# Front of a two-layer sandwich kernel: masking on two engines, tile statistics on ScalarE, other fillers, one norm on VectorE

## The chip, the cores and the metric

One Trainium2 chip, all 8 cores in two dies of four. Each core runs the same program for one tile of 128 output tokens and reads the whole sequence of 512 tokens for it; no core talks to another. The metric is the device time of the slowest core in microseconds. The engines of a core are TensorE (PE; PEld is its weight load), VectorE (DVE), ScalarE (ACT), GpSimd (POOL) and SyncE (SP, which issues nearly all DMAs).

## The reference, cut to what matters

```
x = x + layernorm( layernorm(x) @ (weight * block_mask).T )      # "mix"; block_mask: a 32x32 block is kept if its mask sum is > 0
x = x + layernorm( ffn0( layernorm(x) ) )                        # 512 -> 1376 -> 512, silu(gate) * up, biases
x = x + layernorm( attention( layernorm(x) ) )                   # one head of 128
x = x + layernorm( ffn1( layernorm(x) ) )                        # ternary weights, int8 steps
```

x is (2, 512, 512) in float32. The layer norms have no gain and no bias, and eps is 1e-5.

## The kernel before, in words

A core holds its 512 tokens as four tiles of 128 tokens (`t` = 0 to 3), its own tile first. Matrices are multiplied in split precision: every float32 operand is kept as a rounded part (`_hi`, a cast on ScalarE) and the rest (`_lo`, a subtraction on VectorE or GpSimd), and three products hi*hi, hi*lo and lo*hi are summed in PSUM. Each engine's queue is an order written out by hand, and semaphores join them.

The front is what comes ahead of the first FFN. SyncE loads tiles 0 and 1 of x, the mask in four chunks of 128 input features (`k`), the mix weight in four chunks, tiles 2 and 3 of x, and then the FFN weights. `centre(t)` (L878) takes the statistics of a tile on VectorE and gives ScalarE the negative mean; `norm_in("in0", t)` (L577) on ScalarE only centres the tile. The missing division is made good in the norm behind the mix by `eps_mix` (L901). TensorE transposes the tile (`transpose_tile`, L1179), ScalarE casts it (`xT_high`, L526) and VectorE takes the rest (`xT_low`, L854). For the mask VectorE sums each row's blocks (`sum_blocks`, L859), TensorE sums over the rows of a block with a matrix of ones (`spread_blocks`, L1191), VectorE makes 0 or 1 of it (`keep_blocks`, L865), and GpSimd multiplies the weight by it (`mask_chunk`, L464). The masked chunk is split by `mix_high` on ScalarE (L593) and `mix_low` on VectorE (L871). TensorE then multiplies tiles 0 and 1 (`mix_chunk_high`, `mix_chunk_low`), 24 matmuls of 512 columns, transposes tiles 2 and 3, and multiplies those (`mix_tokens_high`, 16 matmuls; `mix_tokens_low`, 4 for each tile).

While TensorE is at tiles 2 and 3, tiles 0 and 1 go through two norms: the result's statistics and its root on GpSimd (`root`, L420), the residual, the statistics and root of `in1`, the scaled tile on ScalarE (`norm_in`), its transposition, `xT_high` and `xT_low`. Only then can `gate_up(0)`, the first unit of the first FFN, begin (L1238, its first matmuls at L1172). GpSimd's queue in this stretch is root(mix 0), root(mix 1), gate_low(0), root(in1 0), up_low(0), root(in1 1), gate_low(1) (L487 to L493); `gate_low(0)` and `up_low(0)` wait for `gu_high(0)`, the cast of the first FFN weights on ScalarE (L530, L607). From `gate_up(0)` on the order isn't touched by the change, apart from one small VectorE instruction. `keep_warm(n)` (L1186) issues n matmuls of 128x128 zeros whose result nobody reads.

## Time and profile before

| | us |
|---|---|
| median of 3 runs | 179.68 |
| the three runs | 193.73, 177.84, 179.68 |
| the profiled execution | 178.44 |
| its span on the slowest core (core 2) | 176.6 |
| spans of the eight cores | 174.5 to 176.6 |
| TensorE busy, of the span | 161.1 (91%) |
| VectorE | 129.0 (73%) |
| ScalarE | 88.1 (50%) |
| GpSimd | 61.9 (35%) |

The span runs from the first to the last instruction of a core; the execution's own time is 1.8 us more. The profile page of this kernel is taken on core 2, and the trace has all eight cores. A timeline row reads: start, duration, engine, line, operation, output<-input, shape, count, and in brackets how long the engine had been idle and what released it. The granted clock of 1.00 is 2.4 GHz on TensorE, 0.50 is 1.2 GHz.

### The profile page before, as it was taken

What the parts mean: (1) busy time and instruction counts of PE and PEld (TensorE: products, weight loads), DVE (VectorE), ACT (ScalarE), POOL (GpSimd) and SP (SyncE); (2) the same over time, 40 slices, a digit from 0 to 9 for tenths busy, and PEclk for the clock granted to TensorE, in tenths of its full rate; (3) what the DMA queues carried; (4) which work ended last, traced back from release to release, by engine and by line L of the source; (5) the groups of instructions that cost most, each with busy time, mean ns of one, the idle gap of its engine ahead of it and who ended that gap; (6) DMA issues with size and microseconds to landing.
All of it is one profiled execution on the core that took longest, in us unless ns stands there. A gap on an engine that the chain in (4) does not pass through costs nothing.

```text
span 176.6 us, 2899 instructions; the slowest of 8 cores (174.5 to 176.6 us)
## 1 busy us (share of the span) xinstructions
PE 161.1 (91%) x1017; PEld 139.9 (79%) x1017; DVE 129.0 (73%) x261; ACT 88.1 (50%) x156; POOL 61.9 (35%) x66
## 2 busy tenths in 40 slices
PE   7739999999999999999999999999999999998810
PEld 7637876998999888888888999998798878777710
DVE  0568598885877546287897657297998798999693
ACT  3604467547655563255584425123767974733410
POOL 2019059761344847073472335122213611000001
PEclk9985899999999999999999999999999999999995
DMA  5896778413176300999978631200000241000001
GB/s 153 150 294 174 293 203 289 132 60 119 23 242 189 146 0 0 289 236 344 330 244 254 256 133 32 89 4 2 0 0 0 90 153 59 0 0 4 0 0 61
DMA packets 9519, 22.29 MB, mean 126 GB/s; under 512 B 1568, under 2 KB 1952, under 8 KB 9504
## 3 DMA queue, kind: packets, MB, share of 16 engines
q1 hardware_dynamic: 9360, 22.04, 41.0%
q8 instruction: 8, 0.13, 0.3%
q10 hardware_dynamic: 144, 0.07, 0.1%
q14 instruction: 7, 0.06, 0.1%
HBM read 21.84 MB, written 0.26 MB: 125 GB/s over the span
## 4 chain that ended last, share of the span: by engine, by line
PE 69%; issue 16%; DMA 5%; DVE 5%; ACT 2%; SPq 1%; POOLq 0%; POOL 0%; DVEq 0%
PE ring L1176 13%; PE ring L1173 13%; PE ring L1172 13%; PE acc L1164 5%; PE acc L1165 5%; PE acc L1166 5%; DMA raw_gu<-mask_dram 5%; PE acc L1211 3%; PE acc L1183 2%; PE acc L1228 2%; PE ring L1189 1%; PE acc L1218 1%; DVE stats L758 1%; ACT y L584 1%; PE acc L1176 1%
## 5 line engine op out<-in xcount | busy, mean ns | idle before, releaser
L430 POOL TENSOR_TENSOR wgu_lo<-raw_gu,wgu_hi 128x512 fp32r<-128x512 f32 x18 | 29.4, 1633 | 35.8 <-ACT wgu_hi L534 35.8
L1173 PE MATMUL ring<-xT_hi,wgu_lo 128*128 128x256 f32 (+1 forms) x120 | 35.6, 318 | 0.0
L1172 PE MATMUL ring<-xT_hi,wgu_hi 128*128 128x256 f32 (+1 forms) x120 | 35.6, 318 | 0.0
L424 POOL TENSOR_TENSOR rstd<-var_eps,minus_half 128x1 f32<-128x1 f32 x19 | 11.0, 579 | 55.0 <-DVE var_eps L765 28.6
L534 ACT CAST wgu_hi<-raw_gu 128x1024 fp32r<-128x1024 f32 x21 | 21.9, 1048 | 5.2 <-DMA raw_gu<-ffn_gu_dram 5.2
L1172 PEld LDWEIGHTS ring<-xT_hi,wgu_hi 128*128 128x128 f32 x120 | 22.8, 190 | 2.1 <-ACT xT_hi L528 0.2
L1173 PEld LDWEIGHTS ring<-xT_hi,wgu_lo 128*128 128x128 f32 x120 | 22.8, 190 | 1.9
L1176 PE MATMUL ring<-xT_lo,wgu_hi 128*128 128x256 f32 (+1 forms) x120 | 23.5, 318 | 0.0
L848 DVE TENSOR_TENSOR wd_lo<-raw_d,wd_hi 128x512 fp32r<-128x512 f32 x16 | 22.6, 1416 | 0.3 <-ACT wd_hi L539 0.3
L562 ACT CAST g_hi<-prod 128x256 fp32r<-128x256 f32 (+2 forms) x17 | 8.0, 470 | 29.2 <-DVE prod L911 29.2
L828 DVE TENSOR_TENSOR wgu_lo<-raw_gu,wgu_hi 128x512 fp32r<-128x512 f32 x18 | 15.6, 869 | 9.2 <-ACT wgu_hi L534 9.2
L1176 PEld LDWEIGHTS ring<-xT_lo,wgu_hi 128*128 128x128 f32 x120 | 18.5, 190 | 1.6
L1164 PE MATMUL acc<-wd_hi,g_hi 128*128 128x512 f32 x40 | 15.8, 396 | 0.0
L1165 PE MATMUL acc<-wd_lo,g_hi 128*128 128x512 f32 x40 | 15.7, 392 | 0.0
L1166 PE MATMUL acc<-wd_hi,g_lo 128*128 128x512 f32 x40 | 15.6, 389 | 0.0
L911 DVE SCALAR_TENSOR_TENSOR prod<-ring,bu,sil 128x256 f32<-128x256 f32 (+1 forms) x17 | 9.5, 557 | 7.6 <-issue 4.1
L552 ACT ACTIVATE sil<-ring,bg 128x256 f32<-128x256 f32 (+1 forms) x17 | 9.1, 536 | 10.7 <-PE ring L1176 10.7
L920 DVE TENSOR_TENSOR g_lo<-prod,g_hi 128x256 fp32r<-128x256 f32 (+2 forms) x17 | 8.7, 511 | 7.2 <-ACT g_hi L562 7.2
L758 DVE BATCH_NORM_STATS2 stats<-x 128x6 f32<-128x512 f32 x12 | 8.2, 686 | 4.5 <-DMA x<-x_in_dram 4.4
L539 ACT CAST wd_hi<-raw_d 128x512 fp32r<-128x512 f32 x18 | 11.0, 614 | 0.3 <-DMA raw_d<-ffn_d_dram 0.3
L1402 PE MATMUL ring<-wgu_hi,xT_hi 128*128 128x512 f32 (+1 forms) x24 | 9.1, 383 | 0.0
L1403 PE MATMUL ring<-wgu_lo,xT_hi 128*128 128x512 f32 (+1 forms) x24 | 8.8, 373 | 0.0
(207 smaller groups left out, 341.5 us busy)
## 6 DMA issues: line engine op xcount, KB each, us to landing
raw_gu<-ffn_gu_dram SPq DMA_DIRECT2D x22, 512.0 KB, 5.1
raw_d<-ffn_d_dram SPq DMA_DIRECT2D x22, 256.0 KB, 5.3
x<-x_in_dram SPq DMA_DIRECT2D x4, 256.0 KB, 6.0
raw_gu<-mask_dram SPq DMA_DIRECT2D x4, 256.0 KB, 8.2
raw_gu<-w_mix_dram SPq DMA_DIRECT2D x4, 256.0 KB, 8.4
raw_gu<-w_qkv_dram SPq DMA_DIRECT2D x1, 768.0 KB, 4.3
bo<-b_o_dram SPq DMA_DIRECT2D x1, 256.0 KB, 3.0
raw_gu<-w_o_dram SPq DMA_DIRECT2D x1, 256.0 KB, 4.6
```

The costliest lines, as they stand in the source:

```text
L424: G.tensor_tensor(rstd[:, e:e + 1], var_eps[:, e:e + 1], minus_half[:], ALU.pow).then_inc(rstd_ready, 1)
L430: G.tensor_tensor(lo[:, 0].rearrange("p k m -> p (k m)"), raw_gu[:, r, 0:KC * P], f32(hi[:, 0].rearrange("p k m -> p (k m)")), ALU.subtrac ...
L534: S.copy(gu_parts(g)[0].rearrange("p a k m -> p (a k m)"), raw_gu[:, r]).then_inc(gu_hi_ready, 1)
L539: S.copy(down_parts(g)[0], raw_d[:, g % NR]).then_inc(d_hi_ready, 1)
L828: V.tensor_tensor(lo[:, 1].rearrange("p k m -> p (k m)"), raw_gu[:, r, KC * P:], f32(hi[:, 1].rearrange("p k m -> p (k m)")), ALU.subtract ...
L848: V.tensor_tensor(lo, raw_d[:, g % NR], f32(hi), ALU.subtract).then_inc(d_lo_ready, 1)
L1164: nc.tensor.matmul(dst, w_hi, m_hi, start=first, stop=False)
L1165: nc.tensor.matmul(dst, w_hi, m_lo, start=False, stop=False)
L1166: ins = nc.tensor.matmul(dst, w_lo, m_hi, start=False, stop=last)
L1172: nc.tensor.matmul(dst, w[0], m[0], start=start and q == 0, stop=False)
L1173: nc.tensor.matmul(dst, w[late], m[1 - late], start=False, stop=False)
L1176: ins = nc.tensor.matmul(dst, w[1 - late], m[late], start=False, stop=stop and q == len(terms) - 1)
```

## The change

- GpSimd masks chunks 0 and 2, VectorE masks chunks 1 and 3; `masked` becomes one semaphore for each chunk.
- Tiles 2 and 3 have no `centre` on VectorE any more. ScalarE sums the tile with the accumulator of an Identity (`sum_x`), scales the sum to a negative mean, centres the tile (`centre_x`), and later squares it with the accumulator (`square_x`), which gives VectorE `eps_mix` of tiles 2 and 3.
- Both `xT_low` of tiles 0 and 1 stand ahead of the mask sums on VectorE, `keep_blocks(0)` stands ahead of the fourth sum, and `eps_mix` of tiles 0 and 1 ahead of `keep_blocks(1)`.
- Fillers: 12, 12, 12, 12 become 8, 32, 26, 20.
- The mix of tiles 0 and 1 ends with all of tile 0 ahead of tile 1, where it went chunk by chunk.
- The norm `in1` of tile 1 moves from ScalarE (with `in_shift` on VectorE) to VectorE alone, behind one `xT_low`.

The new semaphores and three small buffers are left out of the diff.

```diff
--- before.py
+++ after.py
@@ -26,7 +26,7 @@
-WARM_UP, WARM_START, WARM_IN1, WARM_PROB, WARM_NORMS, WARM_FFN1 = 40, 12, 10, 8, 42, 4
+WARM_UP, WARM_T, WARM_SUMS, WARM_KEEP, WARM_MASK, WARM_IN1, WARM_PROB, WARM_NORMS, WARM_FFN1 = 40, 8, 32, 26, 20, 10, 8, 42, 4
@@ -64,13 +64,13 @@
-NORMS = ([("in0", t) for t in range(TT)]
+NORMS = ([("in0", t) for t in range(2)]
          + [norm for t0, t1 in HALVES for name in ("mix", "in1") for norm in ((name, t0), (name, t1 - 1))]
-SCALED = [*(("in0", t) for t in range(TT)), *(("in1", t) for t in range(TT)), ("in2", 0), ("in2", 1), ("in2", 2)]
+SCALED = [("in0", 0), ("in0", 1), ("in1", 0), ("in1", 2), ("in1", 3), ("in2", 0), ("in2", 1), ("in2", 2)]
@@ -98,7 +98,7 @@
-    return e + 1 - TT
+    return e + 1 - 2
...
@@ -355,7 +360,8 @@
                 if g < 2:
-                    sp.wait_ge(masked, 2 * g + 2)
+                    sp.wait_ge(masked[2 * g], 1)
+                    sp.wait_ge(masked[2 * g + 1], 1)
                 elif g < NR:
@@ -467,7 +473,7 @@
                                 stage[:, k].rearrange("p (b c) -> p b c", c=BLK),
-                                keep[:, k].unsqueeze(2).broadcast_to([P, D // BLK, BLK]), ALU.mult).then_inc(masked, 1)
+                                keep[:, k].unsqueeze(2).broadcast_to([P, D // BLK, BLK]), ALU.mult).then_inc(masked[k], 1)
@@ -482,8 +488,8 @@
                 G.memset(ones_blk[b * BLK:(b + 1) * BLK, b * BLK:(b + 1) * BLK], 1.0).then_inc(ones_set, 1)
-            for k in range(KC):
-                mask_chunk(k)
+            mask_chunk(0)
+            mask_chunk(2)
             root("mix", 0)
@@ -591,8 +597,28 @@
             def mix_high(k):
-                act.wait_ge(masked, k + 1)
+                act.wait_ge(masked[k], 1)
                 S.copy(chunk(wide_hi, k), masked_w[:, k]).then_inc(mix_hi_ready, 1)
+
+            def sum_x(t):
+
+                act.wait_ge(x_loaded[t], 16)
+                S.activation(y[:, t], x[:, t], ACT.Identity, accum_out=x_sum[:, t - 2:t - 1]).then_inc(x_sum_ready, 1)
+                act.wait_ge(x_sum_ready, t - 1)
+                S.activation(x_shift[:, t - 2:t - 1], x_sum[:, t - 2:t - 1], ACT.Identity,
+                             scale=-1.0 / D).then_inc(x_shift_ready, 1)
+
+            def centre_x(t):
+
+                act.wait_ge(x_shift_ready, t - 1)
+                act.wait_ge(y_ready, T_IN0 + t)
+                S.activation(y[:, t], x[:, t], ACT.Identity, bias=x_shift[:, t - 2:t - 1]).then_inc(y_ready, 1)
+
+            def square_x(t):
+
+                act.wait_ge(y_ready, T_IN0 + t + 1)
+                S.activation(sil[:, t - 2], y[:, t], ACT.Square,
+                             accum_out=x_square[:, t - 2:t - 1]).then_inc(x_square_ready, 1)
@@ -600,16 +626,18 @@
                 mix_high(k)
-            norm_in("in0", 2, T_IN0)
-            norm_in("in0", 3, T_IN0)
+            for t in (2, 3):
+                sum_x(t)
+                centre_x(t)
             xT_high(T_IN0, 2, ring[:, 2])
             xT_high(T_IN0, 3, ring[:, 3])
+            square_x(2)
+            square_x(3)
             gu_high(0)
...
             xT_high(T_IN1, 0, acc[:, 0])
-            norm_in("in1", 1, T_IN1)
             d_high(1)
@@ -806,7 +834,7 @@
                 if name == "mix":
-                    dve.wait_ge(eps_mix_ready, 1)
+                    dve.wait_ge(eps_mix_ready, 1 + t // 2)
                 norm(name, t, acc[:, t], meanwhile, eps_mix[:, t:t + 1] if name == "mix" else EPS)
@@ -862,6 +890,14 @@
+            def mask_chunk(k):
+
+                dve.wait_ge(keep_ready, k // 2 + 1)
+                dve.wait_ge(mix_loaded[k], 16)
+                V.tensor_tensor(masked_w[:, k].rearrange("p (b c) -> p b c", c=BLK),
+                                stage[:, k].rearrange("p (b c) -> p b c", c=BLK),
+                                keep[:, k].unsqueeze(2).broadcast_to([P, D // BLK, BLK]), ALU.mult).then_inc(masked[k], 1)
+
             def keep_blocks(h):
@@ -883,22 +919,23 @@
             centre(1)
-            for h in range(2):
-                for k in range(*HALVES[h]):
-                    sum_blocks(k)
+            xT_low(T_IN0, 0, ring[:, 0])
+            xT_low(T_IN0, 1, ring[:, 1])
+            sum_blocks(0)
+            sum_blocks(1)
+            sum_blocks(2)
             keep_blocks(0)
-            xT_low(T_IN0, 0, ring[:, 0])
+            sum_blocks(3)
+            dve.wait_ge(aggr_done, 2)
+            e = NORM["in0", 0]
+            V.tensor_scalar(eps_mix[:, 0:2], mv[:, e:e + 2, 1], EPS, EPS, ALU.add, ALU.mult).then_inc(eps_mix_ready, 1)
             keep_blocks(1)
-            xT_low(T_IN0, 1, ring[:, 1])
+            mask_chunk(1)
             mix_low(0)
             mix_low(1)
-            centre(2)
+            mask_chunk(3)
             mix_low(2)
-            centre(3)
             mix_low(3)
-            dve.wait_ge(aggr_done, TT)
-            e = NORM["in0", 0]
-            V.tensor_scalar(eps_mix[:], mv[:, e:e + TT, 1], EPS, EPS, ALU.add, ALU.mult).then_inc(eps_mix_ready, 1)
@@ -933,10 +970,12 @@
             xT_low(T_IN0, 2, ring[:, 2])
-            in_shift("in1", 1)
+            norm_in("in1", 1, T_IN1)
             xT_low(T_IN0, 3, ring[:, 3])
...
             own_shift("mix")
+            dve.wait_ge(x_square_ready, 2)
+            V.tensor_scalar(eps_mix[:, 2:4], x_square[:], EPS / D, EPS * EPS, ALU.mult, ALU.add).then_inc(eps_mix_ready, 1)
             xT_low(T_IN1, 1, acc[:, 1])
@@ -1202,23 +1241,21 @@
-            def mix_chunk_high(k):
+            def mix_chunk_high(k, t):
                 pe.wait_ge(mix_hi_ready, k + 1)
-                for t in range(2):
-                    wait_xT(T_IN0, t + 1)
-                    for x_part in (xT_hi, xT_lo):
-                        nc.tensor.matmul(acc[:, t], x_part[:, k, tok(t)], chunk(wide_hi, k),
-                                         start=k == 0 and x_part is xT_hi, stop=False)
-
-            def mix_chunk_low(k):
+                wait_xT(T_IN0, t + 1)
+                for x_part in (xT_hi, xT_lo):
+                    nc.tensor.matmul(acc[:, t], x_part[:, k, tok(t)], chunk(wide_hi, k),
+                                     start=k == 0 and x_part is xT_hi, stop=False)
+
+            def mix_chunk_low(k, t):
                 pe.wait_ge(mix_lo_ready[k], 1)
-                for t in range(2):
-                    ins = nc.tensor.matmul(acc[:, t], xT_hi[:, k, tok(t)], chunk(wide_lo, k), start=False,
-                                           stop=k == KC - 1)
-                    if k == KC - 1:
-                        ins.then_inc(acc_ready, 1)
+                ins = nc.tensor.matmul(acc[:, t], xT_hi[:, k, tok(t)], chunk(wide_lo, k), start=False,
+                                       stop=k == KC - 1)
+                if k == KC - 1:
+                    ins.then_inc(acc_ready, 1)
@@ -1271,22 +1308,26 @@
             transpose_tile(T_IN0, 0, ring[:, 0])
-            keep_warm(WARM_START, ring[:, 2])
+            keep_warm(WARM_T, ring[:, 2])
             transpose_tile(T_IN0, 1, ring[:, 1])
-            keep_warm(WARM_START, ring[:, 2])
+            keep_warm(WARM_SUMS, ring[:, 2])
             pe.wait_ge(ones_set, 1 + P // BLK)
             spread_blocks(0)
-            keep_warm(WARM_START, ring[:, 2])
+            keep_warm(WARM_KEEP, ring[:, 2])
             spread_blocks(1)
-            keep_warm(WARM_START, ring[:, 2])
-            mix_chunk_high(0)
-            mix_chunk_high(1)
-            mix_chunk_low(0)
-            mix_chunk_high(2)
-            mix_chunk_low(1)
-            mix_chunk_high(3)
-            mix_chunk_low(2)
-            mix_chunk_low(3)
+            keep_warm(WARM_MASK, ring[:, 2])
+            for k in range(2):
+                for t in range(2):
+                    mix_chunk_high(k, t)
+            for k in range(2):
+                for t in range(2):
+                    mix_chunk_low(k, t)
+            for t in range(2):
+                mix_chunk_high(2, t)
+            for t in range(2):
+                mix_chunk_high(3, t)
+                mix_chunk_low(2, t)
+                mix_chunk_low(3, t)
             transpose_tile(T_IN0, 2, ring[:, 2])
```

## Rows read from the trace of the kernel before

**Rows 1.** cores view: span of a core, mean granted TensorE clock

```profile
core 1: 174.5 us, clock 0.983
...
core 2: 176.6 us, clock 0.969
```

**Rows 2.** timeline of core 2, first gate matmul: start, duration, engine, line, tiles

```profile
31.46 0.29 PE L1172 MATMUL ring<-xT_hi,wgu_hi 128*128 128x256 f32 x1
```

**Rows 3.** timeline of core 1, the same matmul

```profile
29.46 0.29 PE L1172 MATMUL ring<-xT_hi,wgu_hi 128*128 128x256 f32 x1
```

**Rows 4.** windows of core 2: PE busy, granted clock, DMA share, GB/s

```profile
16.00:18.00 2.00, 2.00 (x6) 0.50 0.62 170
```

**Rows 5.** timeline of core 2, VectorE: second keep_blocks

```profile
13.27 0.19 DVE L868 TENSOR_SCALAR keep<-acc 128x32 f32<-128x32 f32 x1
```

**Rows 6.** timeline of core 2, ScalarE and VectorE: last wide_hi cast, first statistics of acc

```profile
17.72 0.62 ACT L595 CAST wide_hi<-raw_gu 128x512 fp32r<-128x512 f32 x1 [0.84 <-POOL raw_gu L468]
...
22.19 0.70 DVE L758 BATCH_NORM_STATS2 stats<-acc 128x6 f32<-128x512 f32 x1 [2.12 <-PE acc L1218]
```

**Rows 7.** lines L468 and L873 of core 2: min/median/max ns, first and last start

```profile
L468 POOL TENSOR_TENSOR raw_gu<-raw_gu,keep x4: 1046/1272/1497, 12.7 to 16.2; 128x512 f32<-128x512 f32 x4
...
L873 DVE TENSOR_TENSOR wide_lo<-raw_gu,wide_hi x4: 680/777/1319, 14.5 to 19.3; 128x512 fp32r<-128x512 f32 x4
```

**Rows 8.** timeline of core 0, GpSimd: masks three and four

```profile
15.72 2.06 POOL L468 TENSOR_TENSOR raw_gu<-raw_gu,keep 128x512 f32<-128x512 f32 x2 [1.31 <-DMA raw_gu<-w_mix_dram]
```

**Rows 9.** ScalarE groups by shape: busy us, mean ns, idle before

```profile
L584 ACT ACTIVATE y<-x,neg_mr 128x512 f32<-128x512 f32 x4 | 2.9, 721 | 1.4 <-DVE neg_mr L780 1.4
...
L681 ACT ACTIVATION_READ_ACCUMULATOR prob<-acc,neg_max 128x1 f32 x2 | 0.4, 194 | 0.0
...
L534 ACT CAST wgu_hi<-raw_gu 128x1024 fp32r<-128x1024 f32 x21 | 21.9, 1048 | 5.2 <-DMA raw_gu<-ffn_gu_dram 5.2
```

**Rows 10.** timeline of core 2, ScalarE and GpSimd: first w_hi casts, w_lo, two roots

```profile
23.81 2.01 ACT L534 CAST wgu_hi<-raw_gu 128x1024 fp32r<-128x1024 f32 x2
...
25.02 1.29 POOL L430 TENSOR_TENSOR wgu_lo<-raw_gu,wgu_hi 128x512 fp32r<-128x512 f32 x1
...
26.30 0.55 POOL L424 TENSOR_TENSOR rstd<-var_eps,minus_half 128x1 f32<-128x1 f32 x1
...
28.18 0.55 POOL L424 TENSOR_TENSOR rstd<-var_eps,minus_half 128x1 f32<-128x1 f32 x1
```

**Rows 11.** line L773 of core 2: a tile's norm on VectorE

```profile
L773 DVE TENSOR_SCALAR y<-x,mv,rstd x1: 548/548/548, 130.3 to 130.3; 128x512 f32<-128x512 f32 x1
```

**Rows 12.** timeline of core 2, ScalarE and TensorE: second tile's norm, mix matmuls, fillers, transposes

```profile
29.17 0.82 ACT L584 ACTIVATE y<-x,neg_mr,rstd 128x512 f32<-128x512 f32 x1
...
23.58 0.47 PE L1228 MATMUL acc<-wide_hi,xT_hi 128*128 128x512 f32 x1 [0.33 <-ACT xT_hi L528]
...
27.30 0.73 PE L1189 MATMUL ring<-idle 128*128 128x128 bf16 x10
...
27.99 0.66 PE L1183 MATMUL acc<-ident,y 128*128 128x128 f32 x4
```

**Rows 13.** ScalarE groups by shape: table load and Sign

```profile
L589 ACT ACT_TABLE_LOAD x1 | 1.3, 1283 | 1.2 <-PEq L1508 1.2
...
L735 ACT ACTIVATE sil<-prod 128x256 bf16<-128x256 f32 x5 | 2.1, 417 | 6.8 <-DVE prod L1109 6.6
```

**Rows 14.** timelines of cores 1 and 6, TensorE: spread_blocks(0) and its idle before

```profile
10.94 0.38 PE L1194 MATMUL acc<-blk_rows,ones_blk 128*128 128x32 f32 x2 [1.74 <-DVE blk_rows L862]
...
10.79 0.38 PE L1194 MATMUL acc<-blk_rows,ones_blk 128*128 128x32 f32 x2 [1.85 <-DVE blk_rows L862]
```

**Rows 15.** windows after it, of core 6 twice and of core 1

```profile
12.00:13.00 1.00, 1.00 (x11) 0.50 0.95 215
...
14.00:16.00 2.00, 2.00 (x8) 0.84 0.80 251
...
12.00:13.00 1.00, 0.91 (x14) 1.00 1.25 184
```

11 lines of the change are left out of this document (8 added, 3 removed).

## The prediction

> **What bounds the kernel now.** I read the page first: TensorE is busy for 91% of the span, and no other engine is near it. The chain of waits shows where TensorE doesn't set the pace: it begins with the DMA of the mask, goes through the mask sums, fillers and the mix, and then through the norms to the first gate matmul, and from there it is almost all matmuls. So I asked the cores view and the timeline for one thing: when does that gate matmul start, and what follows it? On core 2 it starts at 31.46 in a span of 176.6, on core 1 at 29.46 in 174.5 [rows 1 to 3]. The rest is 145.1 and 145.0. The remainder does not depend on the core, and so **span = start of gate_up(0) + 145.1**. Every microsecond won or lost in the front arrives at the end, and the slowest core counts. All of the change lies in the front.
>
> Why is core 2 late by 2.0? Its granted clock is 0.50 from 16 to 18 us [rows 4], the lower level (1.2 GHz), while core 1's mean clock is higher over the whole run [rows 1]. The last wide_hi cast is at 17.72, but the first statistics of the mix result wait until 22.19, 2.12 of it for a matmul [rows 6]. So before, the slow cores wait for TensorE in the mix. The question is what becomes late once that is mended.
>
> **The change part by part.** I call A the time at which ScalarE has ended its four mix_high casts. Before, on core 2, that is 17.72 + 0.62 = 18.34 [rows 6].
>
> *Masking on two engines.* Keep for the second half is there at 13.27 + 0.19 = 13.46 [rows 5]. I leave it there: the third sum no longer stands behind the fourth, but mask and fillers around it land when they do. Then VectorE's queue is mask 1, low 0, low 1, mask 3. The nearest row for a mask on VectorE is mix_low, also 128x512 with two SBUF inputs: 0.68 when alone, 1.32 at most [rows 7]. GpSimd's mask takes 1.05 alone and 1.50 at most [rows 7], and the long ones are those that run beside the other engine. I take 0.68 three times and 1.32 once, for the one beside mask 2: 3.36, with 0.15 for hand-overs 17.0, and the cast of 0.62 gives A = 17.6, 0.7 earlier than before. The ends: never contended 16.9; always contended, or a late weight (core 0's third mask waited 1.31 for its weight until 15.72 [rows 8]), 18.3, the value of before. That is much less than the 2 masks of 1.27 that leave GpSimd.
> The Trainium skill (GPSIMD Engine Reference, Specifications) says that GpSimd shares its SBUF interfaces with VectorE and contends with VectorE instructions that have two SBUF inputs. By that rule both sides of the split masking are slow whenever they meet, and A stays at 18.3; the trace agrees as far as the spread 0.68 to 1.32 goes.
>
> *VectorE cleared.* Two centres (statistics, aggregate, shift), about 1.0 each, leave the way of mix_low 2 and 3; both xT_low go into the wait for the mask. mix_low(3) is then ready at about 18.3 where it started at 19.3 before [rows 7].
>
> *Fillers.* 86 in place of 48 in these four places, at about 0.07 (10 took 0.73 [rows 12]), 2.7 more in all. They fill waits: after the 32 TensorE rests about 1 us where it rested 1.74 to 1.85 before [rows 14]. On core 6, after the idle of 1.85, the clock is 0.50 from 12 to 13 and back to 0.84 on average from 14 to 16 [rows 15]; on core 1, after 1.74, it is 1.00. So I expect the early fall to be gone on most cores, and the mix to take 24 matmuls at 0.23 (16 later ones took from 23.58 to 27.30 [rows 12]) from about 14.3, where the second keep, made at 13.46 at the latest, and the last 20 fillers, with the clock up, leave TensorE: tile 0 is done at about 19.0 and tile 1 at 19.9. Taken alone this is 3 us for core 2 and 1 us for core 1. Fillers that outlast their wait delay the matmuls by a few tenths, which is not the end of the chain as the next part shows.
>
> *ScalarE takes the statistics.* This is the part that costs. Behind A, ScalarE's queue is, by the centring, the accumulator read and a shift of about the read's length [rows 9]: sum 0.72 + read 0.19, shift 0.20, centre 0.72, and the same for tile 3: 3.66, and five dependent hand-overs of 0.04: **A + 3.85**. The transposition of tile 3 takes 0.66 [rows 12], its cast, like the last in rows 6, 0.62: **A + 5.1**. Two squares, 0.91 each: **A + 6.9**. Then gu_high(0), 1.05: **A + 8.0 = 25.6**. Before it ended at 23.81 + 1.06 = 24.87 on core 2, and TensorE's low clock had hidden some of it; on core 1 all of this is 2 us earlier.
> What is queued behind it is GpSimd: gate_low(0) stands ahead of root(in1 0) and up_low(0) ahead of root(in1 1). From the end of gu_high(0) to the end of root(in1 1) it is 28.18 + 0.55 - 24.87 = 3.86 [rows 10]. GpSimd does nothing but work in this stretch, and so it can't catch up: the second root ends at **A + 11.85 = 29.45**. The statistics are there long before; it is the weights' cast that is late now.
>
> *The second tile's norm on VectorE.* Root to scaled tile: 0.03 + 0.55 [rows 11] in place of 28.73 to 29.99 [rows 10, 12], a gain of 0.7. From the scaled tile to the gate matmul it was 31.46 - 29.99 = 1.47; now xT_low of tile 2 or 3 stands behind the norm on VectorE, and the four mix_tokens_low(3) wait for it: 0.65 for it and 1.0 for them, 1.65. Together **A + 14.05 = 31.65**.
>
> *Small things at nothing.* Two eps_mix instructions in place of one (0.16), and the other order at the end of the mix: covered by waits for TensorE. The FFN loads are released about 1 to 2 us earlier; nobody waits for them, as gu_high(0) stands behind the statistics. If that cover were gone they would still be early.
>
> **The sum:** 31.65 - 31.46 = +0.2 for core 2, and about +2 for core 1, as all cores are now tied to ScalarE and no more to their clock. Span 31.65 + 145.1 = 176.75, and with the 1.84 around the span (178.44 - 176.6) **178.6 us**. That is 1.1 under the median shown of 179.68, of which a good part is that this profiled execution was itself under the median.
>
> **Rivals.**
> 1. *A new idle of TensorE lets the clock fall (slower).* The 16 matmuls of tiles 2 and 3 start at A + 4.5, when tile 3 is transposed, and with the ten fillers take 3.72 + 0.73: they end at A + 8.95. The transposition of in1 tile 0 needs root(in1 0), 26.30 + 0.55 - 24.87 = 1.98 behind gu_high(0), then shift 0.25 and norm 0.85: A + 11.1. That is an idle of 2.1, where the trace of before had none: its fillers ended as this tile came. It decides from about 1.8: after 1.74 the clock held, after 1.85 it fell [rows 14, 15]. For it: 2.1 is above both. Against it: my idle is a difference of two long sums, good to half a microsecond. Price: core 6 was low for about 3 us and core 2 for longer [rows 4, 15]; the matmuls in it take twice as long, less half a microsecond of slack: 1.2 to 2.8. **179.8 to 181.4**, say 180.3.
> 2. *ScalarE isn't late, the mended mix comes through (faster).* If the statistics cost less than said, or gu_high(0) ends at 23.6 or earlier, GpSimd isn't late and every core looks like core 1 with 0.2 to 0.7 off: gate at 29.3, span 174.4, **176.2**. For it: core 1 shows that this front can do 29.46. Against it: the sum of ScalarE's steps [rows 9] would have to be 2 us too long, in 8.
> 3. *The squares switch the function table.* One load takes 1.28 [rows 13]; there and back is 2.57 ahead of gu_high(0), and the time is **181.2**. Against it: Sign runs between two Silus without a load [rows 13]. The Trainium skill (ScalarE: Activation LUTs, What ACT_TABLE_LOAD costs) puts a drain of about 1.38 us behind each load; by that page's figures it would be an estimated 5.3 us and 183.9.
>
> **How the numbers follow.** Forecast 0.45, rival 1 0.27, rival 2 0.22, rival 3 0.04, others 0.02. A alone moves the forecast from 177.9 (A = 16.9) to 179.3 (A = 18.3). The range reaches into rivals 1 and 2 on both sides: 175.9 to 181.0. About 2% is what a measurement of this kernel tells from no change, 3.6 us. Only the best of rival 2 is faster by that, measured against a median that stood above the profiled time: 0.11. Rival 3 and the far end of rival 1 are slower by that: 0.07. Within it: 0.82.
>
> **What would show it.** In the changed trace: ScalarE busy without a gap from its last wide_hi to the second gu_high; gu_high(0) ending at 25 to 26; GpSimd's gate_low(0) released by it and not by VectorE; root(in1 1) ending near 29.4; gate matmuls at 31 to 32 on all eight cores, with less spread than the 2.0 of before; granted clock 1.00 from 12 to 25; span minus gate start still 145.1. It is wrong if gu_high(0) ends before 24, if the clock falls between 28 and 32, or if the remainder behind the gate start changes.

## The result and the profile after

The changed kernel takes **181.38 us** at the median of 4 runs (181.02 to 181.90), the kernel before 179.53 beside it: a ratio of **1.0145 [1.010, 1.0189]**. One of the four executions of the kernel before took 193.73 in a slow state, which any kernel can fall into; it counts in the 179.53, while the ratios and the times of the experiments leave such executions out. The forecast was 178.6 and its range ended at 181.0. Run once more (e12), the ratio was 1.0089 [1.0056, 1.0122]. The change makes the kernel slower by about 1%, less than the 2% that a single comparison was said to tell, but on the same side both times.

The cores view gives each core's span and mean granted clock; the fastest and the slowest core are shown:

```profile
core 1: 176.7 us, clock 0.990
...
core 4: 178.5 us, clock 0.986
```

No core is as fast as core 1 was before (174.5, [rows 1]), and the slowest is 1.9 above the 176.6 of before, although the clock no longer falls in the front: in core 4's windows of the mix and of the second norms it is 1.00, where core 2 had 0.50 from 16 to 18 [rows 4]. The columns are the window, its length, TensorE busy (matmuls), granted clock, DMA share and GB/s.

```profile
12.00:20.00 8.00, 6.43 (x44) 1.00 0.79 234
26.00:34.00 8.00, 5.89 (x38) 1.00 0.54 203
```

ScalarE's timeline on core 4, the slowest, from its last masked chunk to the first in1 tile:

```profile
17.25 0.62 ACT L601 CAST wide_hi<-raw_gu 128x512 fp32r<-128x512 f32 x1 [0.89 <-POOL raw_gu L474]
18.40 0.62 ACT L601 CAST wide_hi<-raw_gu 128x512 fp32r<-128x512 f32 x1 [0.53 <-DVE raw_gu L897]
...
21.52 0.72 ACT L615 ACTIVATE y<-x,x_shift 128x512 f32<-128x512 f32 x1
22.15 0.56 ACT L534 CAST xT_hi<-ring 128x512 fp32r<-128x512 f32 x1
22.99 0.59 ACT L534 CAST xT_hi<-ring 128x512 fp32r<-128x512 f32 x1 [0.28 <-PE ring L1222]
23.47 0.64 ACT L620 ACTIVATE sil<-y 128x512 f32<-128x512 f32 x1
...
24.10 0.62 ACT L620 ACTIVATE sil<-y 128x512 f32<-128x512 f32 x1
24.62 0.19 ACT L620 ACTIVATION_READ_ACCUMULATOR sil<-y 128x1 f32 x1
24.71 1.99 ACT L540 CAST wgu_hi<-raw_gu 128x1024 fp32r<-128x1024 f32 x2
27.90 0.81 ACT L590 ACTIVATE y<-x,neg_mr,rstd 128x512 f32<-128x512 f32 x1 [1.20 <-DVE neg_mr L814]
```

A is 18.40 + 0.62 = 19.02. The squares (L620, 23.47 to 24.81) stand between the last xT_high and the first FFN weights (L540), and GpSimd waits for these, as its timeline on the same core shows:

```profile
15.71 1.51 POOL L474 TENSOR_TENSOR raw_gu<-raw_gu,keep 128x512 f32<-128x512 f32 x1 [2.12 <-DMA raw_gu<-w_mix_dram]
...
25.82 1.29 POOL L436 TENSOR_TENSOR wgu_lo<-raw_gu,wgu_hi 128x512 fp32r<-128x512 f32 x1 [2.53 <-ACT wgu_hi L540]
27.07 0.55 POOL L430 TENSOR_TENSOR rstd<-var_eps,minus_half 128x1 f32<-128x1 f32 x1
27.59 1.27 POOL L446 TENSOR_TENSOR wgu_lo<-raw_gu,wgu_hi 128x512 fp32r<-128x512 f32 x1
28.95 0.55 POOL L430 TENSOR_TENSOR rstd<-var_eps,minus_half 128x1 f32<-128x1 f32 x1
29.47 1.29 POOL L436 TENSOR_TENSOR wgu_lo<-raw_gu,wgu_hi 128x512 fp32r<-128x512 f32 x1
...
32.15 1.29 POOL L453 TENSOR_TENSOR wd_lo<-raw_d,wd_hi 128x512 fp32r<-128x512 f32 x1
```

VectorE on core 4. The first row is mask 1, the second mask 3, the rest begins with the shift of in1 tile 0:

```profile
15.01 0.69 DVE L897 TENSOR_TENSOR raw_gu<-raw_gu,keep 128x512 f32<-128x512 f32 x1 [1.86 <-DMA raw_gu<-w_mix_dram]
...
17.69 0.68 DVE L897 TENSOR_TENSOR raw_gu<-raw_gu,keep 128x512 f32<-128x512 f32 x1
...
27.65 0.21 DVE L814 TENSOR_SCALAR neg_mr<-mv,rstd 128x1 f32<-128x1 f32 x1 [2.54 <-POOL rstd L430]
27.78 0.68 DVE L786 BATCH_NORM_STATS2 stats<-x 128x6 f32<-128x512 f32 x1
...
28.72 0.15 DVE L793 TENSOR_SCALAR var_eps<-mv 128x1 f32<-128x1 f32 x1
28.79 0.68 DVE L884 TENSOR_TENSOR xT_lo<-ring,xT_hi 128x512 fp32r<-128x512 f32 x1
29.54 1.50 DVE L801 TENSOR_SCALAR y<-x,mv,rstd 128x512 f32<-128x512 f32 x1
...
32.28 1.17 DVE L978 TENSOR_SCALAR eps_mix<-x_square 128x2 f32<-128x2 f32 x1
33.37 0.68 DVE L884 TENSOR_TENSOR xT_lo<-acc,xT_hi 128x512 fp32r<-128x512 f32 x1
```

Two rows are far longer than their kind: the norm took 1.50, where that instruction took 0.55 before [rows 11], and eps_mix, 128x2 elements, 1.17, where 0.16 was expected. Each began just behind a GpSimd instruction of 1.29 (29.47 and 32.15) and ended at or shortly behind its end (30.76 against 31.04; 33.44 against 33.45). What hangs on both is in TensorE's timeline:

```profile
28.77 0.65 PE L1222 MATMUL acc<-ident,y 128*128 128x128 f32 x4 [1.46 <-ACT y L590]
...
32.73 0.28 PE L1211 MATMUL ring<-xT_hi,wgu_hi 128*128 128x256 f32 x1
...
34.11 0.74 PE L1215 MATMUL ring<-xT_lo,wgu_hi 128*128 128x256 f32 x4 [0.27 <-DVE xT_lo L884]
```

The gate matmul starts at 32.73 = A + 13.71. The xT_lo matmuls of the first unit (L1215) start 1.38 behind it and wait for VectorE. Before, on core 2, they started 0.97 behind its gate start of 31.46 and waited for nothing:

```profile
32.43 0.64 PE L1176 MATMUL ring<-xT_lo,wgu_hi 128*128 128x256 f32 x4
```

On seven cores of the changed kernel the gate starts A + 13.70 to 13.72, on core 3 A + 13.88; before it was A + 11.52 to 13.18, the larger values on cores whose clock was at 0.50 for longest. The profiled execution is 19.02 + 13.71 + 145.77 + 2.52 = 181.02: A, the way to the gate, the rest of the span, and what lies around the span. The forecast was 17.6 + 14.05 + 145.1 + 1.84.

### The profile page after: what moved, and what is told of

It reads as the page before. It is cut to its first block, busy times and chain, and to the rows that moved or that the text cites. A ratio compares the mean times of both kernels' runs of the same rounds, so it can differ in the third digit from the quotient of the medians.

```text
span 178.1 us, 2981 instructions; the slowest of 8 cores (176.7 to 178.5 us)
## 1 busy us (share of the span) xinstructions
PE 160.6 (90%) x1055; PEld 139.7 (78%) x1055; DVE 131.2 (74%) x258; ACT 90.3 (51%) x165; POOL 58.9 (33%) x64
## 4 chain that ended last, share of the span: by engine, by line
PE 53%; issue 17%; DVE 11%; DMA 6%; ACT 5%; POOL 3%; SPq 2%; POOLq 0%; DVEq 0%
PE ring L1215 11%; PE ring L1212 11%; PE ring L1211 11%; DMA raw_gu<-w_mix_dram 6%; PE acc L1203 5%; PE acc L1204 5%; PE acc L1205 5%; DVE stats L786 3%; POOL rstd L430 2%; PE acc L1222 1%; SPq L393 1%; SPq L395 1%; ACT y L590 1%; DVE y L801 1%; PE acc L1215 1%
## 5 line engine op out<-in xcount | busy, mean ns | idle before, releaser
L1215 PE MATMUL ring<-xT_lo,wgu_hi 128*128 128x256 f32 (+1 forms) x120 | 23.6, 319 | 0.3 <-DVE xT_lo L884 0.3
L856 DVE TENSOR_TENSOR wgu_lo<-raw_gu,wgu_hi 128x512 fp32r<-128x512 f32 x18 | 17.8, 990 | 8.1 <-ACT wgu_hi L540 8.1
L540 ACT CAST wgu_hi<-raw_gu 128x1024 fp32r<-128x1024 f32 x21 | 21.8, 1044 | 2.8 <-DMA raw_gu<-ffn_gu_dram 2.8
L876 DVE TENSOR_TENSOR wd_lo<-raw_d,wd_hi 128x512 fp32r<-128x512 f32 x16 | 20.7, 1300 | 0.0
L1215 PEld LDWEIGHTS ring<-xT_lo,wgu_hi 128*128 128x128 f32 x120 | 18.5, 190 | 2.0 <-DVE xT_lo L884 0.5
L786 DVE BATCH_NORM_STATS2 stats<-x 128x6 f32<-128x512 f32 x10 | 6.9, 687 | 4.8 <-DMA x<-x_in_dram 4.7
L1228 PE MATMUL ring<-idle 128*128 128x128 bf16 x150 | 9.7, 219 | 0.0
L1228 PEld LDWEIGHTS ring<-idle 128*128 128x128 bf16 x150 | 8.9, 99 | 0.6 <-issue 0.5
```

The lines of the kernel that those rows point to most:

```text
L540: S.copy(gu_parts(g)[0].rearrange("p a k m -> p (a k m)"), raw_gu[:, r]).then_inc(gu_hi_ready, 1)
L856: V.tensor_tensor(lo[:, 1].rearrange("p k m -> p (k m)"), raw_gu[:, r, KC * P:], f32(hi[:, 1].rearrange("p k m -> p (k m)")), ALU.subtract ...
L876: V.tensor_tensor(lo, raw_d[:, g % NR], f32(hi), ALU.subtract).then_inc(d_lo_ready, 1)
L1215: ins = nc.tensor.matmul(dst, w[1 - late], m[late], start=False, stop=stop and q == len(terms) - 1)
L1228: nc.tensor.matmul(dst[:, 0:P], idle[:], idle[:], start=True, stop=True)
```

## The experiments

"Gate" is gate start less A, "rest" is span less gate start, both over the eight cores of the profiled execution, in microseconds. "Longest" is the mean of the longest span of every compared execution, "around" the median of device time less that span. The kernel before beside them had a longest span of 176.3 to 177.3 and 1.78 to 1.82 around it. The intervals of many ratios overlap, and the argument rests on gate and rest, which, where the clock held, agree over the eight cores to a few hundredths and a few tenths.

| run | ratio to before | median us | gate | rest | longest | around |
|---|---|---|---|---|---|---|
| changed kernel | 1.0145 [1.0100, 1.0189] | 181.38 | 13.70-13.88 | 145.7-145.9 | 178.8 | 2.61 |
| e12 changed again | 1.0089 [1.0056, 1.0122] | 180.26 | 13.70-13.73 | 145.8-145.9 | 177.9 | 2.35 |
| e1 norm on ScalarE | 1.0054 [1.0022, 1.0086] | 179.37 | 13.21-13.24 | 145.2-145.4 | 177.0 | 2.53 |
| e2 eps_mix later | 1.0050 [1.0018, 1.0082] | 179.81 | 13.70-13.73 | 145.4-145.6 | 177.7 | 2.32 |
| e3 squares later | 1.0019 [0.9987, 1.0052] | 179.09 | 12.49-12.53 | 145.7-146.0 | 176.8 | 2.23 |
| e4 roots first | 0.9970 [0.9935, 1.0006] | 178.07 | 11.20-11.48 | 145.9-146.2 | 176.0 | 2.12 |
| e5 statistics on VectorE | 1.0030 [1.0003, 1.0056] | 179.55 | 13.53-13.56 | 144.9-145.0 | 177.2 | 2.65 |
| e6 all masks on GpSimd | 1.0097 [1.0060, 1.0134] | 180.83 | 13.70-13.72 | 145.8-145.9 | 178.3 | 2.62 |
| e7 old fillers | 1.0101 [1.0046, 1.0157] | 180.75 | 13.72-15.43 | 145.8-146.0 | 179.0 | 1.85 |
| e8 new fillers alone | 0.9971 [0.9938, 1.0003] | 178.45 | 11.51-12.98 | 145.1-145.2 | 176.2 | 2.07 |
| e9 four edits | 0.9998 [0.9967, 1.0030] | 178.63 | 11.52-11.58 | 146.1-146.4 | 176.4 | 2.00 |
| e10 GpSimd waits | 1.0017 [0.9984, 1.0050] | 178.62 | 12.88-12.91 | 145.0-145.2 | 176.6 | 1.83 |
| e11 e5 and e1 | 1.0067 [1.0032, 1.0102] | 179.26 | 13.03-13.08 | 145.4-145.5 | 177.2 | 2.36 |
| e13 e3 and e10 | 0.9974 [0.9944, 1.0004] | 177.72 | 11.68-11.72 | 145.0-145.2 | 175.5 | 2.18 |
| e14 no fillers ahead of in1 | 1.0109 [1.0075, 1.0143] | 179.93 | 13.70-14.54 | 145.0-145.9 | 178.3 | 1.78 |
| e15 e8, ten fillers fewer | 0.9982 [0.9946, 1.0018] | 178.55 | 11.52-13.33 | 145.0-145.2 | 176.9 | 1.78 |
| e16 e13, ten fillers fewer | **0.9943 [0.9905, 0.9981]** | 177.55 | 11.68-11.71 | 145.0-145.4 | 176.1 | 1.78 |

### The norm and eps_mix on VectorE: e1, e2, e10

e1 gives tile 1's norm back to ScalarE (with its shift on VectorE); everything else is the changed kernel.

```diff
             xT_high(T_IN1, 0, acc[:, 0])
+            norm_in("in1", 1, T_IN1)
             d_high(1)
...
-            norm_in("in1", 1, T_IN1)
+            in_shift("in1", 1)
             xT_low(T_IN0, 3, ring[:, 3])
```

> The changed kernel with the in1 norm of tile 1 back on ScalarE (and its in_shift on VectorE). In the changed kernel this norm took 1.51 us on VectorE beside GpSimd's gate_low(1), and the gate matmul starts at A + 13.71 on every core (A: end of the fourth mix_high cast). Theory P (the VectorE instructions that meet GpSimd on SBUF are stretched, and this eats the gain of the moved norm and more): norm ends 0.4 to 0.5 earlier, xT_low of tile 3 no longer stands behind it, gate at A + 13.0 to 13.1, time 0.5 to 0.8 us under the changed kernel. Rival Q (the norm on VectorE is no loss, since mix_tokens_low and GpSimd set the gate anyway): A + 13.7, no change. Rival R (the move is a gain as the prediction had it, 0.7): gate at A + 14.4, slower by 0.7.

The gate comes at A + 13.21, 0.1 past the first theory's range and far from both rivals' numbers, and the rest is 145.3. The move that was to gain 0.7 costs 0.5 at the gate and 0.5 behind it. eps_mix still took 1.05 here.

e2 puts eps_mix behind the xT_low that the first unit waits for.

```diff
             own_shift("mix")
+            xT_low(T_IN1, 1, acc[:, 1])
             dve.wait_ge(x_square_ready, 2)
             V.tensor_scalar(eps_mix[:, 2:4], ...)
-            xT_low(T_IN1, 1, acc[:, 1])
```

> The changed kernel with the new eps_mix instruction of tiles 2 and 3 (1.17 us on VectorE where 0.16 was expected) behind xT_low of in1 tile 1 instead of ahead of it. In the changed kernel span minus gate start is 145.8 to 145.95 on all cores, before 145.1, and the first late block of the gate matmuls starts 1.38 behind the gate start, before 0.97. Theory P: the long eps_mix holds back that xT_low, and TensorE waits for it: with the edit 0.97 again, span minus gate start 145.3 or less, 0.5 to 0.7 us faster than the changed kernel; the eps instruction itself falls to 0.2 when nothing of GpSimd lies beside it, or stays at 1.2 elsewhere. Rival Q (the rest grew for another reason, such as later FFN loads or the statistics of mix tiles 2 and 3): 145.8 stays, time as the changed kernel.

The gate stayed at 13.72, the rest fell by 0.4 and L1215 started 0.95 behind the gate: so 0.4 of the rise of the rest is eps_mix standing ahead of that xT_low. About 0.3 of it stays. In its new place eps_mix took 0.44, and it still stands ahead of the norms of tiles 2 and 3.

e10 keeps VectorE's order, and lets GpSimd's gate_low(1) begin only when the norm is done.

```diff
             root("in1", 1)
+            pool.wait_ge(y_ready, T_IN1 + 2)
             gate_low(1)
```

> The changed kernel with GpSimd's gate_low(1) waiting until the norm of in1 tile 1 on VectorE is done. Theory P (the 1.51 us of that norm are contention with GpSimd's gate_low(1) beside it): the norm takes 0.55 as at L773 before, and the gate comes about 0.9 earlier, A + 12.8; gate_low(1) and up_low(1), which gate_up(1) needs 2.9 us behind the gate, are about 0.6 later, with room. Time 0.8 us under the changed kernel. Rival Q (the instruction takes 1.5 us here for another reason, its operands or its place behind xT_low): 1.5 again, gate at A + 13.7, time the same or slower.

VectorE's timeline on core 0 of e10:

```profile
27.40 0.55 DVE L802 TENSOR_SCALAR y<-x,mv,rstd 128x512 f32<-128x512 f32 x1
...
29.19 0.16 DVE L979 TENSOR_SCALAR eps_mix<-x_square 128x2 f32<-128x2 f32 x1
```

and GpSimd's:

```profile
28.03 1.29 POOL L436 TENSOR_TENSOR wgu_lo<-raw_gu,wgu_hi 128x512 fp32r<-128x512 f32 x1 [0.66 <-DVE y L802]
29.27 1.30 POOL L446 TENSOR_TENSOR wgu_lo<-raw_gu,wgu_hi 128x512 fp32r<-128x512 f32 x1
```

The same two VectorE instructions take 0.55 and 0.16 on all eight cores; here the norm ends before GpSimd starts, and eps_mix begins in the last 0.13 of a GpSimd instruction. So neither the instruction nor its operands are slow: it is the GpSimd instruction that it meets. A wait of 0.66 on GpSimd is paid, and 0.8 at the gate and 0.75 behind it come back.

The traces say how the two meet. In nine executions the norm began beside a GpSimd instruction, 0.07 to 0.57 behind that one's start, and took 0.98 to 1.52; in all 72 cases it ended 0.28 to 0.29 behind GpSimd's end. eps_mix ended 0.02 to 0.03 behind it in all 133 cases, whether it took 0.16 or 1.20. So the end of such an instruction hangs on GpSimd's end and not on its own start. It is the same at the other end of the front: on cores 2, 3 and 6 of the changed kernel the first eps_mix met mask 0 on GpSimd and took 0.94, 0.64 and 0.75 in place of 0.16. The Trainium skill (SBUF — State Buffer, Who interferes with whom) says that VectorE and GpSimd share one pair of ports, that a tensor_scalar can enter a mode that needs it, and that the one issued first then keeps the pair for its whole instruction while the other stands still. The traces agree, with GpSimd the first to begin in every one of these cases. Only where the two began within 0.02 of each other (core 5 of e1, core 2 of e6) did eps_mix keep its 0.16.

### The squares ahead of the weights: e3

```diff
             xT_high(T_IN0, 3, ring[:, 3])
-            square_x(2)
-            square_x(3)
             gu_high(0)
             gu_high(1)
+            square_x(2)
+            square_x(3)
             norm_in("in1", 0, T_IN1)
```

> The changed kernel with both square_x behind gu_high(1) on ScalarE instead of ahead of gu_high(0). Theory P (the gate is tied to ScalarE's queue up to gu_high(0), and through it to GpSimd's gate_low(0), root, up_low(0), root): gu_high(0) ends 1.2 to 1.3 earlier behind A, and the gate with it, A + 12.4 to 12.6; time 1.2 us under the changed kernel. Rival Q (TensorE's mix_tokens of tiles 2 and 3, or VectorE's statistics, come next at once): gate moves by less than 0.5. Rival R (the mix and its statistics bound the gate, the squares are free): no change.

Core 1's ScalarE:

```profile
20.79 0.59 ACT L534 CAST xT_hi<-ring 128x512 fp32r<-128x512 f32 x1 [0.27 <-PE ring L1222]
21.27 2.00 ACT L540 CAST wgu_hi<-raw_gu 128x1024 fp32r<-128x1024 f32 x2
23.16 0.63 ACT L620 ACTIVATE sil<-y 128x512 f32<-128x512 f32 x1
```

The gate starts 1.21 nearer to A, as the first theory had it: the whole of the squares' 1.24 (23.47 to 24.71 in the changed kernel) was on the path, and the two squares now fill the wait of 1.20 ahead of the first in1 norm.

### Whose turn on GpSimd: e4

```diff
             root("mix", 1)
-            gate_low(0)
             root("in1", 0)
-            up_low(0)
             root("in1", 1)
+            gate_low(0)
+            up_low(0)
```

> The changed kernel with both in1 roots ahead of gate_low(0) and up_low(0) in GpSimd's queue. Theory P (the roots were late only as GpSimd's queue waits for gu_high(0)): root(in1 0) moves from about A + 8.05 to A + 5.5, both tiles are normed 2 us or more earlier, and the gate is then held by up_low(0), which ends two 1.28 us instructions behind gu_high(0), or by ScalarE, which is busy up to gu_high(1): gate at A + 11 to A + 12, time 1.5 to 2.5 us under the changed kernel. Rival Q (the gate is held by gate_low(0) and up_low(0) themselves or by TensorE's work at tiles 2 and 3): gate later than A + 12.8, less than 1 us won.

GpSimd and, in the last row, VectorE on core 1 of e4:

```profile
24.22 0.55 POOL L430 TENSOR_TENSOR rstd<-var_eps,minus_half 128x1 f32<-128x1 f32 x1 [1.24 <-DVE var_eps L793]
26.10 0.55 POOL L430 TENSOR_TENSOR rstd<-var_eps,minus_half 128x1 f32<-128x1 f32 x1 [1.33 <-DVE var_eps L793]
26.62 1.27 POOL L436 TENSOR_TENSOR wgu_lo<-raw_gu,wgu_hi 128x512 fp32r<-128x512 f32 x1
...
27.18 1.00 DVE L801 TENSOR_SCALAR y<-x,mv,rstd 128x512 f32<-128x512 f32 x1 [0.55 <-POOL rstd L430]
```

The gate comes 2.2 to 2.5 earlier: that the roots stood behind the weights' work is shown. But they are not free yet: the second waits 1.33 for its own statistics, which stand on VectorE behind the shift of tile 0, and so behind the first root (27.65, 27.78 in the changed kernel). The norm (0.98 to 1.30) and eps_mix (1.18 to 1.20) still meet GpSimd; in the last row the norm ends at 28.18, 0.29 behind GpSimd's end at 27.89.

### Undoing the statistics and the sharing: e5, e6, e11

e5 takes tiles 2 and 3 back to VectorE. With them eps_mix is one instruction again, behind mix_low(3).

```diff
-            for t in (2, 3):
-                sum_x(t)
-                centre_x(t)
+            norm_in("in0", 2, T_IN0)
+            norm_in("in0", 3, T_IN0)
             xT_high(T_IN0, 2, ring[:, 2])
             xT_high(T_IN0, 3, ring[:, 3])
-            square_x(2)
-            square_x(3)
...
             mask_chunk(3)
+            centre(2)
             mix_low(2)
+            centre(3)
             mix_low(3)
```

> The changed kernel with the statistics of tiles 2 and 3 back on VectorE (centre between the mix_low, as before); masking shared, fillers and the in1 norm of tile 1 on VectorE as changed. Theory P (ScalarE's queue sets the gate): without sums, shifts and squares, gu_high(0) ends about A + 5 to A + 5.5 in place of A + 6.75, and the gate comes at A + 12.0 to 12.4; mix_low(3) is 2 us later, which GpSimd's wait hides in part. Time 1.2 us under the changed kernel. Rival Q (the cleared VectorE queue was worth as much as ScalarE's load cost): within 0.4 us of the changed kernel.

Core 4's ScalarE:

```profile
19.30 0.72 ACT L590 ACTIVATE y<-x,neg_mr 128x512 f32<-128x512 f32 x1 [0.39 <-DVE neg_mr L805]
20.91 0.72 ACT L590 ACTIVATE y<-x,neg_mr 128x512 f32<-128x512 f32 x1 [0.89 <-DVE neg_mr L805]
23.42 1.07 ACT L534 CAST xT_hi<-ring 128x512 fp32r<-128x512 f32 x2 [1.79 <-PE ring L1219]
24.38 2.01 ACT L540 CAST wgu_hi<-raw_gu 128x1024 fp32r<-128x1024 f32 x2
```

I had put the gate at 12.0 to 12.4; it came at 13.54. The theory missed, and at the gate the rival was right, though not in the time, which is 0.6% under e12's. Of the 6.5 that ScalarE worked between A and the end of gu_high(0) 3.0 are spared, but it now waits 3.1 there, because the centres, behind mask 3 on VectorE, hold back both tiles and both last mix_low (the first statistics of the mix at A + 3.15 in place of A + 1.3 to 1.75). The gain in time lies in the rest (145.0): with no squares, eps_mix left that place.

e11 undoes e1's part as well, so that sharing, order and fillers remain:

```diff
--- e5_stats_dve
+++ e11_share_only
             xT_high(T_IN1, 0, acc[:, 0])
+            norm_in("in1", 1, T_IN1)
...
-            norm_in("in1", 1, T_IN1)
+            in_shift("in1", 1)
```

> The changed kernel with the statistics of tiles 2 and 3 back on VectorE and the in1 norm of tile 1 back on ScalarE; shared masking, new fillers and new order of the mix are left of the change. Theory P: with the statistics on VectorE the first statistics of the mix come at A + 3.15, and with the norm on ScalarE the gate follows them by 9.3 as before: A + 12.4; with A as in the changed kernel the time is about 178, 1 us or so under before. Rival Q (as before, A + 11.5): 177. Rival R (sharing delays A by contention on most cores): at or above the time of before.

The gate came at 13.03 to 13.08 where 12.4 was expected, and the time, above that of before, is the last rival's, but not by its cause: A was not late (16.65 to 18.27). Against e8 (11.52, all masks on GpSimd) the sharing without the statistics on ScalarE loses 1.5 at the gate, as in e5. What it gains at A, e6 asks:

```diff
-            mask_chunk(0)
-            mask_chunk(2)
+            for k in range(KC):
+                mask_chunk(k)
...
             keep_blocks(1)
-            mask_chunk(1)
             mix_low(0)
             mix_low(1)
-            mask_chunk(3)
```

> The changed kernel with all four masks on GpSimd again. The gate stays at A + 13.7 in every theory; it is A that is asked for. Theory P (two masks beside each other on one SBUF slow both, and the weights land late, so sharing wins less than the two masks of 1.05 to 1.27 us that leave GpSimd): the median of A over the cores rises from 17.7 by 0.5 to 1.0, time 0.5 to 1 us slower than the changed kernel. Rival Q (A is set by the landing of the weights alone): A and time unchanged. Rival R (contention eats it all): A falls, faster.

A rose as the first theory had it: its median is 18.42, against 17.71 and 17.30 in the two profiled executions of the changed kernel. The time did not: the ratio is 1.0097 against 1.0089 (e12), which these runs can't tell apart. Over all profiled executions A is 18.25 on average with all masks on GpSimd (4 executions, 32 cores) and 17.60 with shared masks (14 executions, 112 cores), the slowest of eight 19.11 against 18.65. I estimate from this that sharing is worth about 0.5; no time shows it, and A differs by four times as much between the cores of one execution (17.05 to 19.02 in the changed kernel).

### The fillers: e7, e8, e14, e15

```diff
--- e7_old_fillers (in the changed kernel)
-... WARM_T, WARM_SUMS, WARM_KEEP, WARM_MASK, WARM_IN1 ... = ... 8, 32, 26, 20, 10 ...
+... WARM_T, WARM_SUMS, WARM_KEEP, WARM_MASK, WARM_IN1 ... = ... 12, 12, 12, 12, 10 ...
--- e14_no_warm_in1 (in the changed kernel)
+... 8, 32, 26, 20, 0 ...
--- e8_fillers_alone (in the kernel before; keep_warm(WARM_START, ...) four times)
+ keep_warm(8), keep_warm(32), keep_warm(26), keep_warm(20)
--- e15_fillers_less_10 (in the kernel before)
+ keep_warm(8), keep_warm(32), keep_warm(26), keep_warm(10)
```

> The changed kernel with the fillers 12, 12, 12, 12 as before. Theory P (the fillers do hold the granted clock, but behind ScalarE's queue it is worth little): several cores show 0.50 between 12 and 18 us and their mix ends 1 to 2 us later, while most gates stay within 0.5 of A + 13.7; time 0 to 0.7 us over the changed kernel. Rival Q (the clock still sets the gate of the slowest core): gate of the cores with a low clock at A + 15 or later, time 1.5 us or more over the changed kernel. Rival R (86 fillers stand in the way): faster than the changed kernel.

> The kernel before with the new filler numbers (8, 32, 26, 20) and nothing else of the change. Theory P (the early fall of the clock made the slow cores slow, and the fillers mend it): no core shows 0.50 between 12 and 18 us, the gates of all cores come within 0.7 of core 1's 29.46 of before, and the kernel is 1 to 1.8 us faster than before. Rival Q (filler matmuls that outlast their waits delay spread_blocks(1) or the mix by as much): within 0.5 us of before.

The window of the mix on core 0 of e7:

```profile
12.00:20.00 8.00, 7.29 (x30) 0.57 0.82 262
```

and on core 2 of e8:

```profile
12.00:20.00 8.00, 7.65 (x48) 1.00 0.73 237
```

With the old fillers the clock falls in the changed kernel too: seven gates come at A + 14.0 to 15.4, one at 13.72. The first theory had most of them within 0.5 of 13.7; its time, at 0.1% over e12, held, on three executions.

The new ones alone, in the kernel before, take 1.05 off the longest span (176.24 against 177.29), six cores at A + 11.51 to 11.54. Of this 0.67 reaches the median time (178.45 against 179.12), less than the 1 to 1.8 expected, and its interval just takes in no change; the median around the span is 0.26 higher. Nor did the clock hold everywhere: on core 0 it was 0.50 from 10.99 to 14.40, and its gate came at A + 12.98. Seven cores of eight had such a stretch before, one has it here.

> The changed kernel without the ten fillers ahead of the transposition of in1 tile 0. With them TensorE was idle for 1.42 to 1.48 us there on every core and the granted clock stayed at 1.00. Without them the idle is about 2.0. Theory P (the prediction's rival 1: beyond about 1.8 us of idle the clock falls): on at least half of the cores 0.50 shows between 28 and 34 us, span minus gate start or the gate grows by 1 to 2.5 us there, time 1 to 2.5 us over the changed kernel. Rival Q (idle of this length is harmless at this place): clock 1.00 on all cores, gate at A + 13.7, same time.

TensorE on core 2 of e14, ahead of in1 tile 0:

```profile
27.00 0.66 PE L1222 MATMUL acc<-ident,y 128*128 128x128 f32 x4 [2.02 <-ACT y L590]
```

and the window behind it:

```profile
29.00:33.00 4.00, 4.00 (x21) 0.68 0.31 96
```

After an idle of 2.00 to 2.03 the clock fell on four cores and held on four. Where it fell the gate came 0.4 to 0.8 later, a third of rival 1's price, and as much less was then lost to the late xT_low (rest 145.0 to 145.4): gate and rest together are 159.4 to 159.6 on all eight cores. Rival 1's mechanism, with its idle forced, exists, and cost nothing in the span here.

> The kernel before with the new fillers, the last group 10 instead of 20 (8, 32, 26, 10). Over all runs the time around the span (device time less the longest span) was 1.73 to 1.86 us for every kernel with 1017 or 1045 TensorE matmuls, and 1.73 to 3.0, in half or more of the executions above 2.1, for every kernel with 1055. This one has 1045. Theory P (the term goes with the number of TensorE's instructions, and comes in past a number between 1045 and 1055): 1.73 to 1.9 in all executions, and the time 178.0 or less, 0.4 to 0.8% faster than before. Rival Q (it goes with the fillers' place or with what the front does): above 2.1 in half of them, as with 20 fillers (ratio 0.997).

With 1045 matmuls instead of 1055, what lies around the span is 1.75 to 1.82 in every execution. But the time missed the 178.0 expected (178.55): the clock fell on two cores (gates at A + 13.33 and 12.99), where it fell on one in e8, and the longest span is 176.9. Whether the ten fillers are to blame for the second core, one trace each can't say.

### Together: e9, e13, e16, and e12

e9 has e1, e2 and e4, and the squares behind the last xT_high of in1. e13 is e3 and e10. e16 is e13 with WARM_MASK at 10. e12 is the changed kernel, unedited, and came out as its first theory says (1.0089, gate 13.70 to 13.73).

```diff
--- e13_squares_low
             root("in1", 1)
+            pool.wait_ge(y_ready, T_IN1 + 2)
...
-            square_x(2)
-            square_x(3)
             gu_high(0)
             gu_high(1)
+            square_x(2)
+            square_x(3)
--- e16_squares_low_less_10, beside e13
-... WARM_MASK = 20
+... WARM_MASK = 10
```

> The changed kernel with four edits: in1 norm of tile 1 on ScalarE, both in1 roots ahead of gate_low(0) on GpSimd, the squares behind the second xT_high of in1 on ScalarE, eps_mix behind xT_low of in1 tile 1. Theory P (ScalarE's queue and GpSimd's order make the loss, shared masks and fillers are sound): gate at A + 10.4 to 10.9, which is gu_high(0), two w_lo of 1.28 and the handing over; span minus gate start 145.1 to 145.6; time 176.0 to 177.0, 2 to 3 us faster than before. Rival Q (the edits overlap: each of them bounds alone, and the next bound is TensorE's matmuls of tiles 2 and 3 or the norm chain): A + 11.2 to 11.6, time 177 to 178.

> The changed kernel again, unchanged, beside the others on one chip. It has been measured at 1.0145 of before in four executions only, and what lay around the span was 2.5 to 2.7 us there, 1.84 before. Theory P (the slow down is the span's): ratio 1.008 to 1.014, gate at A + 13.7 and span minus gate start 145.8 to 145.95 on all cores. Rival Q (the first four were high by chance of where the weights landed): ratio 1.00 to 1.005 with the same gate behind A.

e9's gate came out at the rival's number (its time, 178.6, is above both theories). The four edits don't add up, as TensorE is next. Core 3's ScalarE waits for its transposition, which stands behind 16 matmuls of tiles 2 and 3 and the fillers:

```profile
27.24 0.59 ACT L534 CAST xT_hi<-acc 128x512 fp32r<-128x512 f32 x1 [1.09 <-PE acc L1224]
```

The squares, now ahead of the first silu, put about 1.1 on the rest (146.1 to 146.4, against 145.0 to 145.2 in e13). The silu doesn't wait for them (on core 3 it waits 0.63 for TensorE), but eps_mix on VectorE does, the norms of tiles 2 and 3 stand behind it, and TensorE waits ahead of their first transposition (core 3):

```profile
31.13 0.30 DVE L981 TENSOR_SCALAR eps_mix<-x_square 128x2 f32<-128x2 f32 x1 [0.54 <-ACT sil L620]
...
41.68 0.66 PE L1224 MATMUL acc<-ident,y 128*128 128x128 f32 x4 [0.68 <-ACT y L590]
```

> The changed kernel with two of the edits together: the squares behind gu_high(1), and GpSimd's gate_low(1) waiting for the in1 norm of tile 1 on VectorE. Alone, the first put the gate at A + 12.5 and the second at A + 12.89 with span minus gate start 145.05. Theory P (a queue ahead of gu_high(0) and a stretched norm are two independent terms of one chain): they add up, gate at A + 11.6 to 11.75, remainder 145.0 to 145.2, time 176.8 to 177.6, faster than before by 0.5% to 1%. Rival Q (TensorE's matmuls of tiles 2 and 3, which held the kernel with all four edits at A + 11.56, take over before): gate no earlier than A + 12.1, time at that of before.

> The changed kernel with the squares behind gu_high(1), gate_low(1) waiting for the VectorE norm, and the last group of fillers 10 instead of 20; 1045 TensorE matmuls. With 20 its gate was at A + 11.7, the rest 145.05, the ratio 0.9974 and the time around the span 1.74 to 2.65. Theory P (around the span, the number of instructions): 1.73 to 1.9 in all executions, ratio 0.992 to 0.995, faster than before beyond the interval. Rival Q (no such threshold): 0.997 again. The 10 fillers less end about 0.55 us earlier; if the clock falls for that, 0.50 shows between 13 and 20 us on some cores.

In e13 the terms do add up: 13.71 - 1.21 - 0.82 = 11.68, measured 11.68 to 11.72. **e16 is 0.57% faster than the kernel before [0.19%, 0.95%]** and by the two ratios to it (0.9943 / 1.0089) about 1.4% faster than the changed kernel: shared masks, the squares in ScalarE's idle time, the norm uncontended, 1.73 to 1.83 around the span. On its core 2 the clock was 0.50 from 12.64 to 16.05, and the gate still came at A + 11.70.

## Why the prediction missed, step by step

The profiled execution is 2.42 above the forecast: A + 1.42, the way to the gate - 0.34, the rest + 0.67, around the span + 0.68. Two steps carry the lesson: A was taken for a core whose weight has landed when the mask is ready, and the instructions moved to VectorE were priced as if GpSimd stood still.

- **The clock and the fillers: right in kind, priced too high.** The clock is 1.00 in 11 to 18 us on all eight cores. Taken alone it was to be 3 us for core 2 and 1 us for core 1. With the new fillers alone (e8) the first statistics of the mix come at A + 2.24 on six cores, against A + 3.84 on core 2 and A + 2.35 on core 1 before: 1.6 and 0.1. Of the longest span it is 1.05.
- **A = 17.6: mis-sized, +1.42.** This is the first term that failed. The prediction started VectorE's queue when keep is ready, at 13.46. On core 4 keep was ready at 13.15, but mask 1 waited 1.86 for its weight until 15.01; from there to the end of mask 3 at 18.37 it is 3.36, the sum that was forecast. [rows 8] had shown such a wait, and the prediction gave it to the end of its range, at 18.3. Over the eight cores mask 1 starts between 12.68 and 15.01, and the queue is 3.35 to 4.45 long. That 17.6 is also the mean of a core (17.60 over 112 cores) is luck: the time is set by the slowest of eight, where A is 18.65 on average.
- **ScalarE's sum, A + 8.0: too long.** It ended at A + 6.7. Neighbouring instructions overlap: the square and its read are 0.63 a piece, not 0.91, y3 was ready at A + 3.2. The order of events was the forecast one, and e3 and e4 show that this queue, and GpSimd's behind it, was the path.
- **"The statistics are there long before": wrong.** var_eps of in1 tile 1, what the second root needs, ended at 28.87, and up_low(0), which stands ahead of that root, at 28.86; e4's wait of 1.33 shows the statistics as the second bound.
- **The norm at 0.55: wrong, 1.50.** The gain of 0.7 was a loss of 0.5 (e1). The prediction weighed contention with GpSimd for the masks, with the Trainium skill (GPSIMD Engine Reference, Specifications), and did not ask the same question of the norm, although gate_low(1) stands right behind root(in1 1) in GpSimd's queue. The trace agrees with contention at either place: 1.51 for mask 2 on GpSimd at 15.71, 1.50 for the norm.
- **Gate at A + 14.05: 13.71.** It is near by luck, as the errors cancel: -1.37 at the end of the second root, +0.99 to the scaled tile, +0.04 for what follows. (The forecast's parts, 11.85, 0.58 and 1.65, add up to 14.08; a hand-over of 0.03 was dropped.)
- **"eps_mix covered by waits" and the rest of 145.1: wrong, +0.67.** It took 1.17 and stood ahead of the last xT_low, which is 0.4 of it (e2), and of the norms of tiles 2 and 3; without the contention all of it is gone (e10).
- **1.84 around the span: wrong, +0.68** in this execution. The median was 1.78 to 1.85 in every kernel with 1017 or 1045 TensorE matmuls and 1.8 to 2.7 in those with 1055 (e8, e15). Why is open.
- **Its own signs of being wrong.** The remainder behind the gate did change. gu_high(0) ended at 23.8 on core 1, before the 24 that was named. The gates came at 30.75 to 32.73, a spread of 2.0 as before, where less was expected.
- **Rivals.** Rival 1: the idle was 1.46, not 2.1, and the clock held; forced to 2.0 it fell on half of the cores (e14). That it decides from about 1.8 does not hold: see the last section. Rival 2 had half of the cause, as gu_high(0) came 1.3 sooner than summed, but no gate was earlier than A + 13.70. e16, with sums and centres still on ScalarE, has the way of which it spoke, A + 11.7 (core 1 before: 11.62). Rival 3: no table load came between Identity, Square and the casts, and the squares ran in 0.63.

The account of the median, against the kernel before on the same chip (e12): clock repaired -1.0 (e8), sharing -0.5 (the estimate under e6), gate 13.71 against 11.52 of a core at full clock +2.2, rest +0.7, around +0.5, together +1.9; measured 180.26 - 178.31 = +1.95, or 1.6 by the ratio. Of the 2.2 the squares are 1.2 (e3) and the norm's meeting with GpSimd 0.8 (e10). With both gone 0.2 is left (e13), which holds the sums and centres on ScalarE, the new order and what the moved norm gains; no run separates these.

## What to carry to other kernels

When work moves to another engine, look at what that engine's neighbour runs at that moment and price the instruction by a row taken beside it; then look one instruction further, at what stands behind it. Work whose result is needed late (the squares) goes into the wait that the same queue has anyway, not ahead of what another engine waits for (e3), and not so late that another engine comes to wait for it (e9). And where the slowest of several cores is timed, a term that varies with the landing of data enters with its maximum.

## What the runs showed of the chip that I had not expected

- A VectorE instruction on 128x2 elements took 1.17 instead of 0.16 when it began 0.13 behind a GpSimd instruction of 1.29 (e10 takes it back to 0.16). Its length is set by what is left of the GpSimd instruction, and so small instructions lose most.
- The length of one idle of TensorE does not decide whether the granted clock falls. Behind the fillers ahead of in1 it held after 1.42 to 1.47 on all cores (changed kernel, e12) and fell on four of eight after 2.00 to 2.03 (e14). Ahead of spread_blocks(0) it fell after 1.55 on core 3 of e7, to 0.50 from 13.62 to 17.03, and stayed at 1.00 after 2.33 on core 6 of e15. The 1.74 and 1.85 of [rows 14] were two cores, and no bound:

```profile
12.04 0.38 PE L1233 MATMUL acc<-blk_rows,ones_blk 128*128 128x32 f32 x2 [1.55 <-DVE blk_rows L890]
...
11.80 0.38 PE L1194 MATMUL acc<-blk_rows,ones_blk 128*128 128x32 f32 x2 [2.33 <-DVE blk_rows L862]
```

- Device time less the longest span isn't a constant of a kernel: its largest value was 2.6 to 3.0 in every kernel of 1055 matmuls, and it never passed 1.87 in those of 1017 or 1045, measured beside them.
